# Numbering a cell's edges by lane and then tile, with a triangular product and a key comparison, in the binning stage of a graph kernel

## What was changed

An edge's rank in its cell is now the number of edges of the cell in earlier lanes, over all tiles, and then of those in earlier tiles of its own lane. The first comes from 20 products with a triangular matrix, accumulated in one bank of 102 columns, which ScalarE spreads over the 20 tiles as bf16; the second from a comparison of the 20 keys of a lane with each other, masked to earlier tiles and summed. VectorE multiplies the one-hot by the first, adds the halves and sums 51 + 1 terms per edge. One-hots, slots and values are laid out with the tile innermost. The loops over blocks are unrolled, the products into cells come one block later, and the attribute products alternate between two PSUM buffers. The running sums on GpSimd and the 20 rank operations on VectorE are gone.

```diff
-        hot = [piece(SPAN * HOT).rearrange("p (t b) -> p t b", t=SPAN) for _ in range(QUAD)]
-        sums = [piece(SPAN * HOT).rearrange("p (t b) -> p t b", t=SPAN) for _ in range(2)]
-        carry = [piece(HOT) for _ in range(2)]
-        junk = k.bench[:, 0:SPAN * HOT // 2].bitcast(BF16).rearrange("p (t b) -> p t b", t=SPAN)
-        slot = [piece(SPAN * CELL).rearrange("p (t c) -> p t c", t=SPAN) for _ in range(2)]
-        value = [piece(2 * SPAN * CELL).rearrange("p (t f c) -> p t f c", t=SPAN, f=2) for _ in range(2)]
+        hot = [piece(SPAN * HOT).rearrange("p (b t) -> p b t", t=SPAN) for _ in range(QUAD)]
+        offset = [piece(SPAN * HOT).rearrange("p (b t) -> p b t", t=SPAN) for _ in range(2)]
+        slot = [piece(SPAN * CELL).rearrange("p (c t) -> p c t", t=SPAN) for _ in range(2)]
+        value = [piece(2 * SPAN * CELL).rearrange("p (f c t) -> p f c t", t=SPAN, f=2) for _ in range(2)]
...
-                done = {}
-                for n, t in enumerate(order):
-                    if t - 1 in done:
-                        pool.wait_ge(sum_step, s * adds + done[t - 1])
-                    target = carry[b] if t == split - 1 else sums[b][:, t + 1, :]
-                    last = pool.tensor_tensor(target, sums[b][:, t, :], hot[u][:, t, :], ALU.add)
-                    last.then_inc(sum_step, 1)
-                    if t != split - 1:
-                        done[t] = n + 1
-                pool.wait_ge(sum_step, s * adds + adds)
-                pool.sem_inc(sums_ready)
...
+            for s in range(BLOCKS):
+                u, b = s % QUAD, s % 2
                 pool.wait_ge(slot_ready, s + 1)
                 after(pool, binned, s - 1)
-                pool.sem_inc(go)
                 pool.tensor_tensor(
-                    value[b], slot[b].unsqueeze(2).to_broadcast([P, SPAN, 2, CELL]),
-                    span[u][:, 1:3, :].rearrange("p f t -> p t f").unsqueeze(3).to_broadcast([P, SPAN, 2, CELL]),
-                    ALU.mult).then_inc(value_done, 1)
-
-            def body(i):
-                for u in range(QUAD):
-                    running(i, u)
-                    if u > 0:
-                        values(i, u - 1)
-                    elif not isinstance(i, int):
-                        values(i - 1, QUAD - 1)
-
-            body(0)
-            with pool.Fori(1, QUADS) as i:
-                body(i)
-            values(QUADS - 1, QUAD - 1)
+                    value[b], slot[b].unsqueeze(1).to_broadcast([P, 2, CELL, SPAN]),
+                    span[u][:, 1:3, :].unsqueeze(2).to_broadcast([P, 2, CELL, SPAN]), ALU.mult).then_inc(value_done, 1)
...
+            dve.tensor_copy(lanes, k.iota1[:, 0:HOT].unsqueeze(2).to_broadcast([P, HOT, SPAN]))
+            dve.tensor_copy(slots, k.iota[:, 0:CELL].unsqueeze(2).to_broadcast([P, CELL, SPAN]))
+            dve.tensor_tensor(prior, k.iota[:, 0:SPAN].unsqueeze(1).to_broadcast([P, SPAN, SPAN]),
+                              k.iota[:, 0:SPAN].unsqueeze(2).to_broadcast([P, SPAN, SPAN]), ALU.is_lt)
+            dve.wait_ge(consts, 5)
...
+            def onehot(s):
+                u, at = s % QUAD, 4 * s
+                dve.wait_ge(span_ready[u], s // QUAD * 16 + 16)
+                dve.tensor_scalar(keyed[u], span[u][:, 0, :], float(-P * s), None, ALU.add).then_inc(mask_step, 1)
+                dve.wait_ge(mask_step, at + 1)
+                dve.tensor_scalar(above, keyed[u], 0.5, None, ALU.is_ge).then_inc(mask_step, 1)
                 after(dve, binned, s - (QUAD - 1))
-                dve.tensor_scalar(above, span[u][:, 0, :], block_iota[:, u, 0:1], None, ALU.is_ge
+                dve.tensor_tensor(hot[u], keyed[u].unsqueeze(1).to_broadcast([P, HOT, SPAN]), lanes,
+                                  ALU.is_equal).then_inc(hot_ready, 1)
+                dve.tensor_tensor(same, keyed[u].unsqueeze(1).to_broadcast([P, SPAN, SPAN]),
+                                  keyed[u].unsqueeze(2).to_broadcast([P, SPAN, SPAN]), ALU.is_equal
                                   ).then_inc(mask_step, 1)
-                dve.wait_ge(mask_step, s * 2 + 1)
-                dve.sem_inc(go)
-                dve.scalar_tensor_tensor(member[u], span[u][:, 0, :], block_iota[:, u, HOT - 1:HOT], above,
-                                         ALU.is_le, ALU.mult).then_inc(mask_step, 1)
-                dve.wait_ge(mask_step, s * 2 + 2)
-                dve.sem_inc(go)
-                dve.tensor_tensor(hot[u], span[u][:, 0, :].unsqueeze(2).to_broadcast([P, SPAN, HOT]),
-                                  block_iota[:, u, :].unsqueeze(1).to_broadcast([P, SPAN, HOT]),
-                                  ALU.is_equal).then_inc(hot_ready, 1)
-
-            def ranks(i, u):
-                s, b = i * QUAD + u, u % 2
-                dve.wait_ge(ranked, s + 1)
-                for t_ in range(SPAN):
-                    j, at_ = t_ // RANKS, t_ % RANKS * HOT
-                    last = dve.scalar_tensor_tensor(junk[:, t_, :], hot[u][:, t_, :], 1.0,
-                                                    rank_bank(j)[:, at_:at_ + HOT], ALU.mult, ALU.mult,
-                                                    accum_out=rank[b][:, t_:t_ + 1])
-                last.then_inc(rank_done, 1)
-                dve.wait_ge(rank_done, s + 1)
-                dve.tensor_tensor(place[b], rank[b], span[u][:, 3, :], ALU.mult).then_inc(rank_step, 1)
-                dve.wait_ge(rank_step, s * 2 + 1)
-                dve.tensor_tensor(place[b], place[b], span[u][:, 4, :], ALU.add).then_inc(rank_step, 1)
-                dve.wait_ge(rank_step, s * 2 + 2)
-                dve.sem_inc(go)
-                dve.scalar_tensor_tensor(spilled[:, bass.ds(s * SPAN, SPAN)] if not isinstance(s, int) else
-                                         spilled[:, s * SPAN:(s + 1) * SPAN],
-                                         place[b], CELL - 0.5, span[u][:, 5, :], ALU.is_ge, ALU.mult)
+                dve.wait_ge(mask_step, at + 3)
+                dve.scalar_tensor_tensor(member[u], keyed[u], HOT + 0.5, above, ALU.is_le, ALU.mult)
+                dve.tensor_tensor(same, same, prior, ALU.mult).then_inc(mask_step, 1)
+                dve.wait_ge(mask_step, at + 4)
+
+            def counted(s):
+                with nc.allow_low_precision(reason="counts up to 19"):
+                    dve.tensor_reduce(prod[:, HOT, :], same, AX.X, ALU.add).then_inc(rank_step, 1)
+
+            def ranks(s):
+                u, b, at = s % QUAD, s % 2, 5 * s
+                dve.wait_ge(spread, s + 1)
+                dve.tensor_tensor(prod[:, 0:HOT, :], hot[u], offset[b], ALU.mult).then_inc(used, 1)
+                dve.wait_ge(used, s + 1)
+                dve.tensor_tensor(prod[:, half:HOT, :], prod[:, half:HOT, :], prod[:, 0:half, :], ALU.add
+                                  ).then_inc(rank_step, 1)
+                dve.wait_ge(rank_step, at + 2)
+                dve.tensor_reduce(rank, prod[:, half:HOT + 1, :].rearrange("p b t -> p t b"), AX.X, ALU.add
+                                  ).then_inc(rank_step, 1)
+                dve.wait_ge(rank_step, at + 3)
+                dve.tensor_tensor(rank, rank, span[u][:, 3, :], ALU.mult).then_inc(rank_step, 1)
+                dve.wait_ge(rank_step, at + 4)
+                dve.tensor_tensor(place[b], rank, span[u][:, 4, :], ALU.add).then_inc(rank_step, 1)
+                dve.wait_ge(rank_step, at + 5)
                 after(dve, value_done, s - 1)
-                dve.tensor_tensor(slot[b], place[b].unsqueeze(2).to_broadcast([P, SPAN, CELL]),
-                                  k.iota[:, 0:CELL].unsqueeze(1).to_broadcast([P, SPAN, CELL]),
+                dve.tensor_tensor(slot[b], place[b].unsqueeze(1).to_broadcast([P, CELL, SPAN]), slots,
                                   ALU.is_equal).then_inc(slot_ready, 1)
                 dve.scalar_tensor_tensor(at_value, place[b], float(EDGE_QUADS), span[u][:, 6, :], ALU.mult, ALU.add
                                          ).then_inc(at_step, 1)
                 dve.scalar_tensor_tensor(inside, place[b], CELL - 0.5, member[u], ALU.is_le, ALU.mult
                                          ).then_inc(at_step, 1)
-                first = dve.value_load(starts[0:1, bass.ds(s, 1)], min_val=0, max_val=TILES - SPAN)
+                dve.scalar_tensor_tensor(spilled[:, s * SPAN:(s + 1) * SPAN], place[b], CELL - 0.5,
+                                         span[u][:, 5, :], ALU.is_ge, ALU.mult)
+                first = dve.value_load(starts[0:1, s:s + 1], min_val=0, max_val=TILES - SPAN)
                 dve.wait_ge(at_step, s * 3 + 2)
-                dve.sem_inc(go)
                 dve.tensor_tensor(at_value, at_value, inside, ALU.mult).then_inc(at_step, 1)
                 dve.wait_ge(at_step, s * 3 + 3)
                 dve.wait_ge(at_added, s + 1)
-                dve.sem_inc(go)
                 window = k.edge_at[:, bass.ds(first, SPAN)]
```

(217 more changed lines are left out.)

31 lines of the change are left out of this document (5 added, 26 removed).

## What the kernel has to compute

```python
edge_index = jnp.stack([src, dst])
x = _layernorm(x + _L0_gnn_ref(x, L0_gnn_W, L0_gnn_b, L0_gnn_gamma, L0_gnn_beta, src, dst), axis=-1)
x = _layernorm(x + _L1_gnn_ref(x, edge_index, ...), axis=-1)
x = _layernorm(x + _L2_gnn_ref(x, edge_attr_64, ...), axis=-1)
x = _layernorm(x + _L3_gnn_ref(x, src, dst, L3_gnn_W), axis=-1)
...
# in the layers, for example:
c_sum = jax.ops.segment_sum(h[src], dst, num_segments=N_NODES)
hidden = jax.nn.relu(jnp.concatenate([h[src], e], axis=-1) @ W1 + b1)
```

## The kernel as it stood

| what | value |
|---|---|
| time, median of 3 runs | 6814.27 us (6807.31 to 6814.66) |
| profiled execution: its time, its span | 6812.71 us, 6811.1 us |
| busy over the span: PE, DVE, ACT, POOL | 72%, 65%, 48%, 61% |
| from 700 to 1000 us: PE, DVE, ACT, POOL busy | 194.93, 268.02, 39.18, 230.51 us of 300 |
| from 700 to 1000 us: granted TensorE clock, DMA share, rate | 0.67, 0.48, 154 GB/s |
| from 1400 to 1500 us: DVE busy | 67.69 us of 100 |

### One profiled run, no edit

The page is one execution under the profiler, slowest core; times in us unless marked ns, Lnnn a source line. Parts: engine busy times, 40 slices in busy tenths (PEclk is TensorE's granted clock), DMA queues, the critical chain, the costliest instruction groups (busy, mean ns, idle before and its releaser), DMA issues. The chain is left out here.

```text
span 6811.1 us, 233486 instructions
## 1 busy us (share of the span) xinstructions
PE 4906.5 (72%) x94208; PEld 3778.6 (55%) x94208; DVE 4396.1 (65%) x10013; ACT 3277.5 (48%) x5108; POOL 4156.5 (61%) x4704
## 2 busy tenths in 40 slices
PE   1666666646676736888688887667667679988988
PEld 0443444435555525666566665555555557766766
DVE  4888888864554465454545554777777766656665
ACT  0111111125454426666556654555555568776766
POOL 1777777767777757877777776888888820000000
PEclk9666666668888868999889998788888889999999
DMA  4444444423333324444344443434333324333333
GB/s 99 152 153 154 159 152 152 160 90 132 127 127 127 127 65 138 156 159 156 124 143 140 141 144 110 147 142 143 138 136 143 138 101 144 141 126 124 125 124 104
DMA packets 465502, 913.10 MB, mean 134 GB/s; under 512 B 253697, under 2 KB 256961, under 8 KB 464598
## 3 DMA queue, kind: packets, MB, share of 16 engines
q1 hardware_dynamic: 307876, 776.11, 33.4%
q10 hardware_dynamic: 102994, 68.66, 3.1%
q0 software_dynamic: 53728, 55.00, 2.5%
HBM read 682.61 MB, written 209.77 MB: 131 GB/s over the span
## 5 line engine op out<-in xcount | busy, mean ns | idle before, releaser
L1630 ACT CAST room<-c_ps_rows 128x768 bf16<-128x768 f32 (+1 forms) x3080 | 2333.2, 803 | 1374.9 <-PE c_ps_rows L1658 1329.0
L1511 POOL DMA_INDIRECT attr_cells<-bench,edge_at x1661 | 2037.3, 1227 | 524.1 <-issue 523.8
L1658 PE MATMUL c_ps_rows<-yw_nm,room 128*32 128x192 bf16 (+1 forms) x49000 | 1513.7, 260 | 839.6 <-DVE room L1534 747.3
L1658 PEld LDWEIGHTS c_ps_rows<-yw_nm,room 128*32 128x32 bf16 x49000 | 1008.3, 100 | 1182.8 <-DVE room L1534 574.3
L1680 PE MATMUL c_ps_sum<-room 128*128 128x192 bf16 (+1 forms) x12250 | 1526.6, 264 | 9.7 <-issue 5.7
L1680 PEld LDWEIGHTS c_ps_sum<-room 128*128 128x128 bf16 x12250 | 1180.2, 148 | 265.6 <-issue 261.0
L1537 DVE TENSOR_TENSOR room<-bench 128x3584 bf16<-128x3584 bf16 x490 | 988.1, 2016 | 0.0
L1534 DVE TENSOR_SCALAR room<-room,lane 128x3200 bf16<-128x3200 bf16 x490 | 526.6, 1075 | 436.1 <-DMA room<-cell_src_rows 345.8
L517 POOL TENSOR_TENSOR yw_nm<-yw_nm 128x102 bf16<-128x102 bf16 x1900 | 703.7, 409 | 0.0
L1569 DVE TENSOR_REDUCE bench<-c_ps_sum 128x64 f32<-128x192 f32 x490 | 173.2, 353 | 812.0 <-PE c_ps_sum L1680 811.8
L1053 PE MATMUL s_ps_attr<-mats,h_nm 64*128 64x64 f32 x3328 | 286.0, 322 | 273.9 <-ACT h_nm L865 147.1
(11 more groups left out here) (345 smaller groups left out, 7115.4 us busy)
## 6 DMA issues: line engine op xcount, KB each, us to landing
room<-cell_src_rows SPq DMA_DIRECT2D x490, 800.0 KB, 5.8
attr_cells<-h_nm SPq DMA_DIRECT2D x98, 832.0 KB, 4.7
yw_nm<-attr_cells SPq DMA_DIRECT2D x98, 832.0 KB, 4.5
room<-cell_dst_rows SPq DMA_DIRECT2D x98, 800.0 KB, 4.3
h_nm<-in_attr SPq DMA_DIRECT2D x208, 256.0 KB, 2.7
attr_edges<-h_nm ACTq DMA_DIRECT2D x208, 256.0 KB, 2.6
bench<-attr_edges SPq DMA_DIRECT2D x208, 256.0 KB
attr_cells<-bench,edge_at POOLq DMA_INDIRECT x1661
```

Of the source, the lines that this page charges most:

```text
L1511: pool.indirect_dma_start(k.attr_cells[:, :], bass.IndirectOffsetOnAxis(ap=k.edge_at[:, at_tile:at_tile + 1].bitcast(I32), axis=0), attr[n ...
L1630: act.copy(got[m % 4][:, 0:BATCH * wide].rearrange("p (a c) -> p a c", a=2), ps_rows[m % 2][:, :].rearrange("p (a c) -> p a c", a=2)[:, :, ...
L1658: mm = pe.matmul(ps_rows[m % 2][c * CELL:(c + 1) * CELL, at:at + wide], hot[d % 2][:, cell * CELL:(cell + 1) * CELL], k.parts3[:, cell, 0: ...
```

## A guess before measuring

VectorE's own list was taken to set the binning block's period: 12.5 us less 0.8 for exchanged work and 1.4 for freed small operations and handshakes gives 10.3 us. Over 100 blocks that saves 220 us: 6,590 us, range 6,470 to 6,725.

## Measured

The edit cost 694.5% of the run time.

The changed kernel takes 54,149.76 us (median of 4 runs, 54,139.57 to 54,166.01); the kernel before takes 6,814.47 us (median of 4). The ratio is 7.945, 95% interval 7.934 to 7.957: slower, nearly eightfold.

What follows compares the result with a forecast made beforehand.

Steps and rivals of the forecast that it cites:

- 2.2 us per block: Binning stage, saving per block: 0.8 us from VectorE's exchanged work and 1.4 us from freed small operations and loop handshakes.
- 100 blocks save 220 us: Binning stage: the block's period falls from 12.5 to 10.3 us, so its 100 blocks save 220 us.
- The strongest way to slower: TensorE in binning: moving columns at a 40-byte stride need 14 us a block, about 6,960 us; slower in all 0.09.
- The block before takes 12.5 us: Binning stage before the change: a block takes 260 us x 20 / 417 = 12.5 us.
- VectorE sets the period: Binning stage: VectorE, busy 268 of 300 us (89%), sets the block's period; GpSimd and TensorE end earlier.
- stays below the period: TensorE in binning: 20 narrow totals replace ten wide products, strided weight loads cost 148 ns, so it stays hidden.
- The bf16 one-hot, product, half add and slots at 0.56 ns per element: VectorE's added work per block: one-hot and product 1.15 us each, half add 0.6, slots 0.4.
- The sum of 1,040 strided terms at 1.1 us: VectorE's added sum per block: 1.1 us, at the f32 one-hot's pace of 1.12 ns per element.
- The 20x20 comparison, mask and count: VectorE's added work per block: these three together 1.3 us, at the f32 one-hot's 1.12 ns per element.
- GpSimd's product still costs about 2 us: Binning stage: GpSimd's product stays after the change and still costs about 2 us a block.
- The period of 10.3 us: Binning stage after the change: a block takes 12.5 - 0.8 - 1.4 = 10.3 us.

## Afterwards

### Why the prediction was wrong

The prediction priced one stage and took it for granted that the rest of the kernel stays as it was. The step that failed is the one that turned 2.2 us per block into "100 blocks save 220 us" and subtracted that from the whole: it needs the kernel behind the stage to take the same path. It does not. The changed numbering made the kernel fall from its cell layers back to its general layers, and these take 52,834 us where the cell layers take 5,350 us. That is the main cause, and it is shown: with the flag set without its count of edges, and the uncounted edges left out, the changed kernel took 6,668.8 us instead of 54,149.8 us.

Why the flag fell: a cell holds 32 edges, and the 192 edges that come after the 32nd of their cell are kept aside by VectorE's maximum, which gives 8 per lane. By tile and then lane, the late edges of a cell are spread, at most 5 in a lane. By lane and then tile they pile up in the high lanes, 24 in one lane, and 64 of them are lost from the count; the flag needs all 212,500. This was a question of the input and of one line outside the diff, not of any row, and the prediction did not ask it. That the limit per lane decides, and not the new arithmetic, is shown from both sides: with the same arithmetic and eight rotating starting lanes (at most 6 in a lane) the kernel took 6,661.7 us, with four (9 in two lanes, so 2 edges too many) 54,185.7 us; and the kernel before, with its old numbering and only 4 kept per lane (2 edges too many), took 54,324.1 us. The figures per lane are counted from the input's indices; no trace shows them.

The strongest way to slower was named, but as the wrong mechanism: slow reads at a 40-byte stride, ending at 6,960 us with TensorE at 14 us a block. The stride is indeed slow, but the block takes 11.6 us with it, and with that block and the cell layers kept, the kernel took 6,668.8 us. No path that leaves the cell layers was named beside it.

The steps inside the stage, one by one:

- The block before takes 12.5 us: a little low. The 100 one-hots started 12.8 us apart on average; over one block in mid-stage it was 12.6 us.
- VectorE sets the period: half right. It did before. After the change TensorE, busy 600 of 600 us, sets it at 11.6 us, above the 10.95 us that the block took when TensorE read neighbouring elements and waited for VectorE.
- TensorE "stays below the period": wrong. A product of 102 columns read at a 40-byte stride came every 0.191 us (3.82 us for 20) against 0.094 us from neighbouring elements. The row that it was argued from, a strided weight load of 148 ns, says nothing about a strided moving operand. A second condition stands beside the stride: TensorE ran at the pace of its lower clock level. Two groups of attribute products took 3.95 us a block, against 2.22 us at the 1.11 us that a group took before at a granted clock of 1.00. An estimate from these rows: at that pace for the attribute products alone, TensorE would need about 9.9 us a block and would be below VectorE's 10.95 us even with the strides. No run shows it.
- The bf16 one-hot, product, half add and slots at 0.56 ns per element: close for the first two, 1.21 and 1.22 us against 1.15 each, and somewhat low for the others, 0.69 and 0.49 us against 0.6 and 0.4.
- The sum of 1,040 strided terms at 1.1 us: mis-sized; 2.00 us, and 1.24 us when the same sum read neighbouring elements. The pace of the f32 one-hot, whose keys and result lie next to each other, did not carry over. The 20x20 comparison, mask and count took 0.57 + 0.36 + 0.56 = 1.49 us against 1.3.
- GpSimd's product still costs about 2 us: right. It blocked a VectorE product of 20 elements to 2.30 us on average, where its neighbours of the same size take 0.17 to 0.18. The Trainium skill, SBUF — State Buffer, section Who interferes with whom, says that a VectorE instruction with two SBUF inputs and a GpSimd instruction that reads SBUF exclude each other for a whole instruction; the trace agrees, 2.58 us beside a GpSimd product of 2.68 us that had started 0.14 us earlier, and the two ended within 0.04 us of each other.
- The period of 10.3 us: with both strides taken away it was 10.18 us, so the whole came out close, but in part by luck: VectorE's bf16 work, comparison and sum took 0.6 us more than they were priced at even then, and the block before was 12.8 us on average, so about 1 us more than was priced fell away. Half of that is the one-hot before, 2.77 us on average where 2.28 was taken off; no run separates the rest. With the strides it is 11.6 us, and the stage gained 131 us instead of 220.

The Trainium skill, SBUF — State Buffer, section Door 1: The DMA port swizzle, says that SBUF is read in lines of 16 bytes and that accesses which cross into a new line each time pay a penalty, so that bf16 can be strided by up to 8 elements for free. Here each element lies 20 elements behind the last. The runs agree in direction: 0.191 against 0.094 us for a product, 2.00 against 1.24 us for a sum. No run tried a shorter stride. VectorE's one-hot, whose innermost 20 elements are neighbours, ran at 0.59 ns per element (1.21 us for 2,040), close to the 0.56 ns of the comparison that it was priced by.

### What to carry to other kernels

Before the durations of a changed stage are summed, list what its results decide: a flag, a fallback, a bound on some list. A change of order that leaves every total the same can still move the extremes of a distribution, and a limit per lane, per tile or per bucket sees only the extremes; here 2 edges of 212,500 cost 47 ms. If such a limit exists, spread the late items on purpose (here one of eight triangular matrices per block, at no cost that the timing shows), and put the tile index innermost only where the readers run along it: here VectorE's elementwise work did, while TensorE's products and the sum over the keys paid for the stride.

### What the runs showed of the hardware

- A moving operand of TensorE in bf16, read every 40 bytes, doubles the pitch of a short product: 0.191 us against 0.094 us for 102 columns with a fresh load of 128 weight columns each. For the products into the cells, with the weights strided too, 20 take 3.91 us against 1.94 us. All four are at the pace of the lower clock level, as the third point shows.
- A sum over 52 bf16 elements that lie 40 bytes apart takes 1.6 times as long as over neighbours (2.00 against 1.24 us for 1,040 elements).
- A granted clock of 1.00 in the profile does not show that TensorE ran at 2.4 GHz. In the kernel before, one f32 attribute product took 272 ns at the median where the clock reads 1.00, and 417 ns where it reads 0.57. In the changed kernel it took 418 ns in the binning stage, where the clock reads 1.00, and 417 ns between 28.3 and 36.8 ms, where it reads 0.50. With TensorE's strides removed it was 418 ns as well. So in the changed kernel the clock's reading up to 10.6 ms is not borne out by the durations, which are those of the 1.2 GHz level. Why it reads so, and why TensorE did not get the higher pace in a stretch where it was busy 600 of 600 us, is open; no run was made for it.

These are the rows behind the last point, groups of 16 such products in the kernel before (granted clock 1.00 and 0.57) and in the changed one (1.00, then 0.50):

```profile
701.09 1.11 PE L1053 MATMUL s_ps_attr<-mats,h_nm 64*128 64x64 f32 x16
...
703.98 1.80 PE L1053 MATMUL s_ps_attr<-mats,h_nm 64*128 64x64 f32 x16 [1.78 <-ACT h_nm L865]
```
```profile
703.08 1.97 PE L983 MATMUL s_ps_attr<-mats,h_nm 64*128 64x64 f32 x16
...
28334.79 1.97 PE L983 MATMUL g_ps_a<-mats,yw_nm 64*128 64x64 f32 x16 [13.44 <-DMA yw_nm<-in_attr]
```
